# An extra unread matmul ahead of each spread of C in a state-space loop

### What does this kernel compute?

```python
dA = jnp.exp(delta[..., None] * A)
dBu = delta[..., None] * Bm[:, :, None, :] * u[..., None]
...
def step(h, inp):
    dA_i, dBu_i, C_i = inp
    h = dA_i * h + dBu_i
    y = jnp.einsum('bdn,bn->bd', h, C_i)
    return (h, y)
```

### Which lines change?

Ahead of each spread but that of step 0, TensorE issues one more matmul with the same moving operand, `parts`, and with `parts` itself as weights in place of the selector. It writes to `ps_c`, which the spread then overwrites; nothing reads it, and it signals nothing.

```diff
             def spread_c(m):
                 H, n = m // STEPS, NS + m % NS
                 after(eng, times_c_dve, dve_before[m])
+                if 0 < m:
+                    eng.matmul(ps_c[:, :], parts[0:3 * BC, H % 2, 0:P], parts[0:3 * BC, H % 2], start=True, stop=True)
                 eng.matmul(ps_c[:, :], pick[0:3 * BC, n:n + 1].broadcast_to([3 * BC, P]), parts[0:3 * BC, H % 2],
                            start=True, stop=True).then_inc(c_done, 1)
```

### Where does the old version spend its time?

How to read it: one execution, slowest core, us unless ns; L and a number is a source line. 1 busy time by engine, 2 the same in 40 slices (tenths; PEclk the granted TensorE clock), 3 DMA queues, 4 the chain that set the end, 5 groups by cost and what they waited for, 6 DMA issues and landing times. The chain is left out here.

```text
span 4099.2 us, 43399 instructions
## 1 busy us (share of the span) xinstructions
PE 3504.4 (85%) x14524; PEld 2190.7 (53%) x14538; DVE 2663.1 (65%) x3958; ACT 1965.5 (48%) x3036; POOL 2295.5 (56%) x1274
## 2 busy tenths in 40 slices
PE   6999999962999977888888888888888866289998
PEld 3555555531666643555555555555555554156665
DVE  5555555357631116898999999999889995764111
ACT  3333333250221215777777777777777755122111
POOL 1111111000654514999999999999999991055553
PEclk8999999985999988899999999999999988699999
DMA  1000010060344440000000000000000005134443
GB/s 66 31 31 31 31 38 29 21 213 10 81 127 107 120 127 27 6 16 16 1 15 16 16 16 16 16 16 16 16 16 1 11 11 160 63 73 112 114 114 69
DMA packets 200094, 206.69 MB, mean 50 GB/s; under 512 B 40288, under 2 KB 186592, under 8 KB 199920
## 3 DMA queue, kind: packets, MB, share of 16 engines
q1 hardware_dynamic: 171248, 169.86, 13.0%
q0 software_dynamic: 28672, 34.63, 4.9%
HBM read 152.99 MB, written 51.45 MB: 50 GB/s over the span
## 5 line engine op out<-in xcount | busy, mean ns | idle before, releaser
L1463 POOL TENSOR_TENSOR b_hc<-b_du,b_b_all 128x1024 f32<-128x1024 f32 x512 | 1200.1, 2380 | 53.9 <-PE b_ps_y L1776 38.5
L1608 ACT ACTIVATE b_ps_a<-b_delta,b_a_log 128x512 f32<-128x512 f32 x1024 | 687.6, 689 | 251.0 <-DVE b_hc L1882 247.5
L1882 DVE TENSOR_TENSOR_SCAN b_hc<-b_ps_a,b_carry,b_hc 128x512 f32<-128x512 f32 x512 | 622.6, 1264 | 53.3 <-ACT b_ps_a L1608 48.6
L1882 DVE TENSOR_TENSOR_SCAN b_hc<-b_ps_a,b_hc 128x512 f32<-128x512 f32 x512 | 607.0, 1214 | 64.6 <-ACT b_ps_a L1608 57.1
L1776 PEld LDWEIGHTS b_ps_y<-b_ident,b_hc 128*128 128x128 f32 x4096 | 520.2, 150 | 175.4 <-issue 73.1
L1776 PE MATMUL b_ps_y<-b_ident,b_hc 128*128 128x128 f32 x4096 | 579.9, 288 | 24.4 <-POOL b_hc L1473 24.4
L1897 DVE TENSOR_TENSOR b_hc<-b_hc,b_ps_c 128x1024 f32<-128x1024 f32 x352 | 422.1, 1199 | 40.9 <-PE b_ps_c L1783 40.0
L231 POOL TENSOR_TENSOR a_sq<-a_hs 128x1024 f32<-128x1024 f32 x16 | 31.0, 1935 | 673.7 <-DVE a_hs L506 673.7
L1473 POOL TENSOR_TENSOR b_hc<-b_hc,b_c_some 128x1024 f32<-128x1024 f32 x160 | 380.5, 2378 | 39.5 <-DVE b_carry L1888 34.9
L370 PE MATMUL a_ring<-a_h,a_w_mlp 128*128 128x512 f32 x768 | 344.5, 597 | 5.7 <-DVE a_h L477 5.7
L853 ACT ACTIVATE f_hid<-f_ring,f_b 128x512 f32<-128x512 f32 x128 | 87.9, 687 | 347.7 <-PE f_ring L944 347.7
(11 more groups left out here) (390 smaller groups left out, 5749.9 us busy)
## 6 DMA issues: line engine op xcount, KB each, us to landing
f_w<-in_f_w SPq DMA_DIRECT2D x32, 1024.0 KB, 7.0
g_w<-in_f_w SPq DMA_DIRECT2D x32, 1024.0 KB, 7.1
a_xt<-in_x SPq DMA_DIRECT2D x16, 512.0 KB, 3.3
a_xr<-in_x SPq DMA_DIRECT2D x16, 512.0 KB, 4.4
x<-a_yt SPq DMA_DIRECT2D x16, 512.0 KB, 3.2
f_xt<-x SPq DMA_DIRECT2D x16, 512.0 KB, 4.6
rows_tab<-f_xn SPq DMA_DIRECT2D x16, 512.0 KB, 3.1
b_xt<-x SPq DMA_DIRECT2D x16, 512.0 KB, 3.8
```

What stands on the lines that cost most here:

```text
L1463: eng.tensor_tensor(hc[:, u % RING], du[:, Hu % 2, 2 * i:2 * i + 2], b_all[:, n].unsqueeze(1).broadcast_to([P, 2, CH]), ALU.mult).then_inc ...
L1608: eng.activation(ps_a[:, q % BANKS], delta[:, H % 2, 2 * i + j], ACT.Exp, scale=a_log[:, 2 * i + j, n:n + 1]).then_inc(a_ready, 1)
L1882: eng.tensor_tensor_scan(h, ps_a[:, (2 * m + j) % BANKS], h, first, ALU.mult, ALU.add).then_inc(scanned, 1)
```

### How long did it take before?

| what | value |
|---|---|
| median of 3 runs | 4103.85 us (4101.59 to 4103.93) |
| profiled execution, its own time | 4100.96 us |
| profiled execution, span | 4099.2 us |
| busy PE / PEld | 3504.4 us (85%) / 2190.7 us (53%) |
| busy DVE / ACT / POOL | 2663.1 us (65%) / 1965.5 us (48%) / 2295.5 us (56%) |
| mean granted TensorE clock | 0.92 |

### Did it help?

Run time went up by 0.91%.

The changed kernel took 4140.19 us in the median of 4 runs (4138.63 to 4141.42), the kernel before 4102.72 us on the same chip: a ratio of 1.0091, with a 95% interval of 1.0078 to 1.0103. It is about 37 us slower, and the profiled execution shows where: the first scan starts at 1599.3 us (before 1600.2), the last one ends at 3430.4 us (before 3393.7). The state-space loop thus grew by 37.7 us, the whole span by 38.9 us: nearly all of the loss lies in the loop.

A forecast was written before the change was run, and what follows sets the result against it. The prediction took GpSimd and VectorE to set the loop's pace, with TensorE the limit only around low-clock stretches. It summed 4103.85 us plus 22 for added matmuls less 12 from the clock to about 4114 us, range 4055 to 4140 us.

The forecast's parts named there:

- That GpSimd and VectorE pace the loop and stop only where TensorE is late, once in a pass: State-space loop: both engines busy over most of a pass of about 112 us; TensorE the limit only around low-clock stretches.
- the three stretches that the prediction read: Places in a pass, TensorE at half clock: GpSimd idle 0.99, 0.76 and 2.34 us, VectorE claimed idle for longer still.
- The cost of the matmuls on the path, 22 us (3 to 4 of them in a pass): In and beside low-clock stretches, about 18 us of a pass: added matmuls cost 1.5 us a pass, 22 us over 15.
- That the clock gives back 12 us: In the state-space loop, more columns could shorten the short falls of TensorE's clock: about 12 us given back.
- That an added matmul fills none of the pause ahead of the known fall: Ahead of the fall, TensorE idle some 2 us: the added matmul waits for the spread's semaphore, so fills none of it.
- That the added matmuls could hold the clock up: Strongest opposing case: clock at 1.00 through most passes, 40 us net gained, about 4063 us; chance of faster 0.36.

### Why the prediction missed the size of the loss

The prediction was 4114 us, in a range of 4055 to 4140 us: a cost of 22 us for added matmuls on the path, less 12 us that a better clock would give back. The kernel came out slower, as forecast, but by 37 us in place of 10, at 4140.19 us, just above the range. Two steps failed: the clock gave nothing back, and the cost of the matmuls was too small.

**The main cause is the added matmuls in the twelve late steps of a pass (12, 13, 15 and from 19 on), the part of the pass in which VectorE and GpSimd wait for TensorE.** A pass has 32 steps, 22 of them with an added matmul; figures per pass are means over the 14 middle passes, those between the first and the last of 16. With the added matmul in the twelve late steps alone the kernel took 4130.49 us, 28 us over the kernel before, though the clock was at half for less time than before (12.9 against 14.1 us per pass from step 17 on). With the matmul in the other ten steps alone it took 4108.97 us, 6 us over.

- *That GpSimd and VectorE pace the loop and stop only where TensorE is late, once in a pass.* Right that they pace it, too narrow in the rest. Steps 0 to 12 kept their mean length to within 0.05 us although 9 of the added matmuls stand there, and VectorE's waits for the spread grew from 40.0 us in 39 waits to 80.2 us in 79. But VectorE also waited for ScalarE's decays, 105.7 us before and 102.1 us after. The clock was low in three places of nearly every pass before, for 3.4 us in the first steps, for 10.2 us from step 24 on and for 3.4 us once more later. And in the three stretches that the prediction read, VectorE was not idle for longer than GpSimd: 3.31 us in all against 4.09 us.
- *The cost of the matmuls on the path, 22 us (3 to 4 of them in a pass).* Right in kind, too small. The twelve late matmuls and the ten others, measured alone, cost 28 and 6 us, 35 us together. The path was taken as the stretches at half clock; but TensorE was also the limit at full clock, where step 13 grew by 0.43 us and step 30 by 0.21 us, about 10 us over 15 passes.
- *That the clock gives back 12 us.* This is the step that failed outright. Nothing was given back in the changed kernel: from step 17 on the clock was low for 15.6 us per pass, before for 14.1 us.
- *That an added matmul fills none of the pause ahead of the known fall (the one near step 24), so that this fall stays.* Right for that fall; in all 14 middle passes of the changed kernel the clock was at half for at least 10.2 us from step 24 on. But ahead of step 20 there is a second pause, 3.4 to 3.6 us long before the change, in which TensorE waits with its gate projections for ScalarE, and the prediction took no account of it. It passed without a fall in 11 of 14 middle passes before and with one in 10 of 14 after, and step 20 grew by 1.32 us in the mean. The warning stood in the trace before: in three of its last four middle passes the clock fell there.
- *That the added matmuls could hold the clock up, so that half of the idle time goes and 4063 us are left.* The clock can be improved, but not by matmuls ahead of the spreads: with eight more of them in the second pause of the changed kernel the time came back to 4101.35 us, as the low clock went down from 15.6 to 9.8 us per pass from step 17 on.

The falls behind the second pause make the smaller part of the loss. In the changed kernel the four middle passes without one took 114.9 us in the mean, already 2.1 us longer than the 112.8 us of such passes before; the ten passes with one took 115.9 us. The falls need no added matmul: one reduction of 0.55 us per pass on VectorE, and nothing else, brought them in 14 of 14 passes and cost 20 us, of which the reductions themselves are 8.7 us. And they are partly paid back later in the pass: with the matmul in the ten other steps alone they came in 14 of 14 passes too, step 20 took 5.22 us in place of 3.84, but step 24 took 3.88 us in place of 4.51, and the whole cost 6 us.

The Trainium skill says in "TensorE: Matmul & The Clock Gate", in Part 1 on the clock gate, that the window over which the gate watches the engine runs freely and does not start anew with the kernel, so that the point at which the clock changes varies. The trace of the kernel before fits that: one pause of 3.4 to 3.6 us, the same instructions on both sides, passed at 1.00 in ten passes running and with a fall in the next three.

What stays open is how the late matmuls' 28 us divide into their plain time and what the clock adds by falling at other places. With the late matmuls alone, the six middle passes without a fall behind the second pause took 113.6 us, against 112.8 us in the 11 such passes of the kernel before, so about 12 us over 15 passes come without such a fall; the other eight passes had one and took 115.3 us. That late matmuls hold off the return of the clock is not shown: it stayed low for 10.2 us from step 24 on in 13 of 14 passes of the kernel before as well. No run held the clock fixed.

### What carries over to other kernels?

Work added to an engine that looks idle is not free: count an added instruction in every step where others wait for its engine, at full clock too, and price it by those waits; here twelve of the 22 places in a pass cost 28 us and the other ten 6 us. Matmuls meant to hold the clock up belong in the pause ahead of a fall: eight of them in one pause of each pass took the kernel before from 4102.68 to 4097.22 us, while one ahead of each spread stood behind the pauses and cost 37 us. Look at every pause of some microseconds in the trace before, those without a fall included: here a delay of half a microsecond per pass took the falls behind one pause from 3 to 14 of 14 passes.

### What did the runs show of the hardware?

A VectorE product of 384 columns with both operands in SBUF took 8.26 us beside a busy GpSimd, where a reduction of 384 columns at the same place took 0.55 us and the loop's own product of 1024 columns, with one operand in PSUM, takes 1.20 us. Timeline of the run with the product:

```profile
2247.77 2.36 POOL L1473 TENSOR_TENSOR b_hc<-b_hc,b_c_some 128x1024 f32<-128x1024 f32 x1
...
2249.10 8.37 DVE L1924 TENSOR_TENSOR b_stats<-b_w_in 128x384 f32<-128x384 f32 x1
2250.10 6.95 POOL L1463 TENSOR_TENSOR b_hc<-b_du,b_b_all 128x1024 f32<-128x1024 f32 x3
```

GpSimd was in an earlier product when VectorE's began, then ran three more back to back and at their usual length, and VectorE's ended 0.42 us after the last of them. The Trainium skill says in "SBUF — State Buffer", in "Who interferes with whom", that a VectorE instruction with two SBUF inputs contends with a GpSimd one that reads SBUF, and that a reduction on this chip does not. The two runs agree.

A stretch of TensorE work without a gap did not bring the clock back at once: in the changed kernel it stayed at 0.50 for 10.2 us or more from step 24 on in all 14 middle passes, while TensorE was busy, for 8.00 of 8.00 us in one such stretch (2372 to 2380 us).
